# Blocks of engine programs closed with a semaphore-only barrier in a graph network with routed experts

**Profile.** One profiled execution on the slowest core, in us unless ns is written; L12 is line 12 of the kernel. 1 busy time (PEld: TensorE's weight loads), 2 busy tenths in 40 slices (PEclk: granted clock), 3 DMA queues, 4 the chain that ended last, 5 costly groups with the idle time before them and its releaser, 6 DMA issues.

```text
span 1903.6 us, 39954 instructions
## 1 busy us (share of the span) xinstructions
PE 1822.8 (96%) x13349; PEld 1187.5 (62%) x13350; DVE 1331.5 (70%) x3372; ACT 738.4 (39%) x1727; POOL 1139.5 (60%) x1183
## 2 busy tenths in 40 slices
PE   6699999999999998999999999999999999999995
PEld 4555555555555554444444444547888999999984
DVE  7996777777777743666676667768987676676663
ACT  6764444544444440111121211215555444444442
POOL 5347767666677735667767676524655566566642
PEclk9899999999999999999999999999999999999998
DMA  8475555555555547888988777784332233333321
GB/s 283 144 248 180 188 185 183 188 182 185 186 198 193 179 172 273 278 297 276 326 267 288 265 254 259 244 278 143 49 50 48 45 49 53 48 53 48 52 35 20
DMA packets 120743, 327.95 MB, mean 172 GB/s; under 512 B 20256, under 2 KB 72224, under 8 KB 113152
## 3 DMA queue, kind: packets, MB, share of 16 engines
q0 software_dynamic: 57696, 140.18, 27.5%
q1 hardware_dynamic: 48768, 172.73, 25.3%
q10 hardware_dynamic: 14112, 12.85, 2.0%
HBM read 213.15 MB, written 112.53 MB: 171 GB/s over the span
## 4 chain that ended last, share of the span: by engine, by line
PE 53%; DVE 3%; DMA 3%; issue 1%; POOL 1%; ACT 0%; ACTq 0%; DVEq 0%; POOLq 0%
PE rp_bank L2044 17%; PE rp_bank L2775 13%; PE rp_bank L2794 13%; PE rp_bank L2062 3%; PE rp_bank L2082 2%; PE rp_bank L2868 2%; PE rp_bank L2883 1%; DMA r_took<-rows_d,take_src 1%; PE rp_bank L2759 1%; DMA r_raw<-in_L_ffn_W_dram 1%; DVE r_junk L2251 1%; DMA w<-w_parts 1%; PE rp_bank L2072 1%; POOL r_took L1937 0%; PE rp_bank L2808 0%
## 5 line engine op out<-in xcount | busy, mean ns | idle before, releaser
L1014 PE MATMUL mp_o<-rows,m_counts 128*128 128x512 f16 x1960 | 485.5, 378 | 3.9 <-ACT m_counts L1140 3.9
L657 POOL DMA_INDIRECT m_x_even<-rows_d,take_src x311 | 375.0, 1206 | 166.5 <-PE mp_x L1027 116.8
L2044 PE MATMUL rp_bank<-rows,adj_ring 128*128 128x512 f16 x1960 | 457.3, 381 | 4.9 <-PEq L188 4.9
L1937 POOL DMA_INDIRECT r_took<-rows_d,take_src x311 | 327.7, 1054 | 171.8 <-PE rp_bank L2062 107.9
L1140 ACT ACTIVATE m_counts<-mp 128x490 f16<-128x490 f32 (+4 forms) x544 | 291.8, 560 | 313.3 <-PE mp L1043 303.8
L2044 PEld LDWEIGHTS rp_bank<-rows,adj_ring 128*128 128x128 f16 x1960 | 191.3, 98 | 220.7 <-issue 9.2
L891 DVE TENSOR_TENSOR m_oh_lane<-lane_b,m_edge_lane 128x1920 f16<-128x1920 bf16 x171 | 198.4, 1160 | 146.7 <-PE mp L1043 144.7
L1014 PEld LDWEIGHTS mp_o<-rows,m_counts 128*128 128x128 f16 x1960 | 181.0, 97 | 179.3 <-issue 10.7
L2775 PE MATMUL rp_bank<-f_xt,w 128*128 128x256 f16 x2304 | 260.9, 274 | 4.4 <-DMA w<-w_parts 4.4
L2794 PE MATMUL rp_bank<-w,f_hh 128*128 x2304 | 259.7, 273 | 0.0
L2775 PEld LDWEIGHTS rp_bank<-f_xt,w 128*128 x2304 | 226.2, 98 | 30.9 <-issue 4.7
(11 more groups left out here) (344 smaller groups left out, 1898.7 us busy)
## 6 DMA issues: line engine op xcount, KB each, us to landing
adj<-m_counts SPq DMA_DIRECT2D x40, 1568.0 KB, 5.8
adj_ring<-adj SPq DMA_DIRECT2D x40, 800.0 KB, 5.2
adj_ring<-adj SPq DMA_DIRECT2D x40, 768.0 KB, 4.9
r_raw<-in_L_ffn_W_dram POOLq DMA_DIRECT2D x16, 1024.0 KB, 9.1
w_parts<-r_parts POOLq DMA_DIRECT2D x8, 1024.0 KB, 6.4
w<-w_parts SPq DMA_DIRECT2D x8, 1024.0 KB
rows<-in_x_turned_dram SPq DMA_DIRECT2D x7, 896.0 KB, 5.0
rows_d<-rows SPq DMA_DIRECT2D x7, 896.0 KB, 5.2
```

Source lines behind the costliest of these rows:

```text
L657: pool.indirect_dma_start(out=took[:, r, :], out_offset=None, in_=k.rows_d[0], in_offset=bass.IndirectOffsetOnAxis(ap=k.take_src[:, i:i + ...
L1014: mm = nc.tensor.matmul(ps_o[q], counts[:, q, s, :], k.rows[0][:, s, :], start=i == 0, stop=i == BLOCKS - 1)
L1937: pool.indirect_dma_start(out=took[:, r, :], out_offset=None, in_=k.rows_d[1], in_offset=bass.IndirectOffsetOnAxis(ap=k.take_src[:, i:i + ...
L2044: mm = nc.tensor.matmul(ps_o[b % 2], adj[:, m % ADJ_RING, at:at + P], rows[:, s, :], start=s == 0, stop=s == BLOCKS - 1)
```

**Starting point.**

- time, median of 3 runs: 1906.08 us (1902.34 to 1910.28)
- the profiled execution's own time: 1905.19 us
- its span, first to last instruction: 1903.6 us
- mean granted TensorE clock: 0.988
- PE busy: 1822.8 us (96%)
- DVE busy: 1331.5 us (70%)
- POOL busy: 1139.5 us (60%)
- ACT busy: 738.4 us (39%)

**Reference program.**

```python
def _gcn_conv(x, W, b, src, dst, n):
    h = x @ W
    ...
    msgs = h[src_sl] * norm[:, None]
    return jax.ops.segment_sum(msgs, dst_sl, num_segments=n) + b

x = x + relu(_gcn_conv(relu(_gcn_conv(_layernorm(x), W1, b1)), W2, b2))

xt = _layernorm(x)
top_p, top_idx = jax.lax.top_k(softmax(xt @ Wr + br), 2)
weights = top_p / top_p.sum(axis=-1, keepdims=True)
h = gelu(einsum('end,edh->enh', layernorm(xt) * ln_g + ln_b, W1) + b1)
y = einsum('enh,ehd->end', h, W2) + b2
x = x + (weights[:, :, None] * y[top_idx]).sum(axis=1)
```

**Modification.**

```diff
@@ -185,7 +185,7 @@
     def give_back():
 
         nc.clear_and_free_semaphores(sems)
-        nc.all_engine_barrier()
+        nc.all_engine_barrier(sem_only=True)
@@ -469,7 +469,7 @@
         stored = [sem(f"m_stored{q}") for q in range(2)]
-        block = st.enter_context(nc.Block())
+        block = st.enter_context(nc.Block(no_gpsimd_drain=True))
...
```

**Forecast.** Where the change acts, no engine's work was taken to bound the kernel, only what stands between the blocks and behind the program's last row. Savings of 0.8 + 3 = about 4 us of 1906.08 gave 1902 us, range 1895 to 1909.

**Outcome.** The kernel needs nearly the same time, 0.36% less.

| | before | after |
|---|---|---|
| median of 16 runs, us | 1905.1 (1901.53 to 1910.28) | 1899.49 (1895.27 to 1905.21) |
| profiled execution, us | 1905.19 | 1901.08 |
| its span, us | 1903.6 | 1899.5 |
| last transfer's row to end of span, us | 13.41 | 8.18 |
| DVE's gap at the seam, us | 2.44 | 2.43 |

The ratio of the times is 0.9964, with a 95% interval of 0.9955 to 0.9974. So the change takes off 1905.1 x 0.0026 to 1905.1 x 0.0045, that is 5.0 to 8.6 us; the two medians of the table differ by 5.6 us, which lies inside this.

What follows compares the result with a forecast made beforehand.

Steps and rivals of the forecast that it cites:

- The term at the seam: Between the two blocks: barriers, semaphore clear, flag and branch take 2.4 us, of which the change saves an estimated 0.8 us.
- The term at the end: After the last addition lands: of 9 us left for POOL's drain and the program's end, the drain gets 3 us, saved.
- The rival: Second block: its earlier start moves POOL's gathers against large loads, adding a wait like PE's 10.96 us; about 1913 us, chance 0.05.

**Why the prediction was right, and which of its terms were off.**

The change saved 5.6 us by the medians (5.0 to 8.6 us by the interval), and the main cause is POOL's drain at the end of the second block, which stood alone on the way from the last addition to the end of the program. In the trace before, it takes 5.17 us there, with every other engine done; after, it is gone, and the stretch from the last transfer's row to the end of the span, the tail, fell by 5.23 us (13.41 to 8.18 us). Put back by itself at that place in the changed kernel, a drain took 5.28 us between two visible rows. With the blocks alone changed the kernel took 1900.06 us against 1905.99 us, and with the barrier in `give_back` alone changed 1908.96 us, so the blocks bring the whole gain.

That the time hardly moves was right, and for the reason given: no work of an engine is touched, and PE is busy for 1822.8 us before and 1823.7 us after. A saving of 4 us in 1906 us was forecast, by two terms. Their errors are of opposite sign, 0.8 us too much and 2.2 us too little, and partly cancel. The stated range, 1895 to 1909 us, would have held the unchanged kernel's 1905.1 us as well, so that the measured time fell inside it says little for the terms.

The term at the seam, between the two blocks, was forecast at 0.8 us and is zero. The step taken was that some of the 2.4 us that lie there would be drain. DVE's gap there was 2.44 us before and 2.43 us after. The first block's drain is not in that gap: in the trace before it runs for 8.63 us from 706.2 us and is over at 714.8 us, while DVE works until 719.37 us. The prediction itself had said that POOL's rings could be drained while DVE still worked, and yet gave the drain 0.8 us. Nor was there anything to win from the second drain, that of the barrier behind the clear: its row is 0.05 us.

The term at the end was forecast at 3 us, a third of the 9 us that the seam's steps left unexplained, and measured 5.17 us. The step that was mis-sized is that third: it was a guess, for which no row of a timeline gave a price; the view of the block's last line in the trace before had it. The larger part of what remained is one branch of PE: in its second execution, at the end of the program, the branch of line 3267 takes 4.45 us before the change and 4.41 us after, against 0.07 us at the seam, and its end is the end of the span. The barriers and the clear, priced at the seam's 2.4 us, took about 1.5 us.

The rival, in which an earlier start of the second block puts one more long wait into the chain, did not decide the outcome, and its price was misread: of the 10.96 us that it gave to PE, PE stood idle for 1.88 us. The chain after has a wait of 12.09 us on a gather that the chain before has not, and PE stood idle for 1.83 us of it. It could hardly have been set off by the change, which started the second block no sooner after the first. The second block ran 2.33 us longer in that one trace; over 16 runs of each kernel the saving, 5.6 us, is no smaller than the tail's.

Open is why some drains of POOL are short whatever lies behind them. The drain in front of the clear of the semaphores took 0.19 us at the end of the changed kernel, where it is the only one behind the block's 552 transfers; a drain written into the program at nearly the same place took 5.28 us. The trace calls both by one name, and no run tells them apart. The clear does not do the work in its place: it took 0.55 us in either kernel.

**What to carry to other kernels.**

A drain of POOL at the end of a block is worth removing where POOL is the last engine to finish, as at the end of this program, whose last act is a transfer issued by POOL; there it was worth 5.2 us. Where POOL idles for longer than the drain before the block ends, as at this seam, there is nothing to win. In this kernel POOL waits by a semaphore for the landing of the last addition before the block ends, with the drain or without it. Steps without rows in a timeline should not be split by a guess: the same steps at another place in the program gave 2.4 us, which was no measure of them here. The view of a line of the program shows its drains, clears and branches with their durations, and a step can also be priced by putting it between two one-element operations and reading the idle time between their rows.

**What the runs showed of the hardware.**

POOL's drain took 5.17 us at the end of the second block and 5.2 to 5.3 us where it was written in behind that block's transfers, 0.24 us after one addition, and 0.15 us right after another drain. POOL had already waited for the landing of every addition when the drain at the block's end began, and no DMA packet moved while it ran, so it does more than wait for data. At the end of the first block it took 8.63 us with 350 transfers behind it, against 552 in the second, so its price does not go by their number alone. The drain in front of the clear of the semaphores took 0.18 to 0.25 us, and once 1.75 us, where POOL still had about 1.5 us of its own additions to do.

From the end of POOL's own work to the end of the program 5.3 us pass in the changed kernel with forty additions before the block's end, and 4.23 us of them are PE's branch. That branch took 4.2 to 4.5 us at the end of every run and 0.07 us at the seam. In the kernels before and after, the instruction queues moved nine packets while it ran; that it waits for them was not tested.
